# Mamba part: projections and dt chain of a batch begun two steps ahead, one log1p operation on ScalarE, rstd in PSUM

## The diff under test

Projections, silus, the dt chain and the squares of batch n+2 are now made in step n (those of batch n+1 before), and z of batch n+1. The silus of batch n+2 and of z of batch n+1 stand behind decay 9 of step n. VectorE's log1p of batch n+1 stands behind scan 9 and has three operations; the fourth, a scale and an offset, is done by ScalarE (`lead`) in the step before. rstd is written to the PSUM bank from which the logarithm was taken, and the norm reads it there. The gate of batch n-1, the norm of batch n+2 and the residual of batch n-1 stand between the scan and the product of states 0, 6 and 7. The softplus on GpSimd is spread behind states 11, 12 and 13. `u` and `mx` have two buffers each.

```diff
-    rstd = sb("rstd", [P, TOK], F32)
...
-    mx = sb("mx", [P, HALF, TOK], F32)
-    u = sb("u", [P, HALF, TOK], F32)
+    mx = [sb(f"mx{q}", [P, HALF, TOK], F32) for q in range(2)]
+    u = [sb(f"u{q}", [P, HALF, TOK], F32) for q in range(2)]
...
-    shifts = sb("shifts", [P, NQ], F32)
+    shifts = sb("shifts", [P, NQ + 1], F32)
...
             def bc_mm(n):
                 pe.wait_ge(s["silu"], n * 2 + 2)
+                if n >= 2 and new_layer(n - 2):
+                    pe.wait_ge(s["wdt"], (new_layer(n - 2) + 1) * 2)
...
+                more, far = n + 1 < STEPS, n + 2 < STEPS
                 return {
                     0: lambda: dx_mm(n),
-                    2: lambda: (bc_mm(n + 1), dt_mm(n + 1, 0)) if n + 1 < STEPS else None,
-                    3: lambda: dt_mm(n + 1, 1) if n + 1 < STEPS else None,
-                    4: lambda: z_mm(n + 1, 0) if n + 1 < STEPS else None,
-                    5: lambda: z_mm(n + 1, 1) if n + 1 < STEPS else None,
-                    6: lambda: out_mm(n - 1) if n else None,
-                    7: lambda: ms(n + 2) if n + 2 < STEPS else None,
-                    10: lambda: xi_mm(n + 2, 0) if n + 2 < STEPS else None,
-                    12: lambda: xi_mm(n + 2, 1) if n + 2 < STEPS else None,
+                    1: lambda: z_mm(n + 1, 0) if more else None,
+                    2: lambda: z_mm(n + 1, 1) if more else None,
+                    3: lambda: ms(n + 2) if far else None,
+                    4: lambda: out_mm(n - 1) if n else None,
+                    7: lambda: xi_mm(n + 2, 0) if far else None,
+                    8: lambda: xi_mm(n + 2, 1) if far else None,
+                    10: lambda: (bc_mm(n + 2), dt_mm(n + 2, 0)) if far else None,
+                    11: lambda: dt_mm(n + 2, 1) if far else None,
                 }
...
+            for n in range(2):
+                ms(n)
+                for h in range(HALF):
+                    xi_mm(n, h)
+                bc_mm(n)
+                for h in range(HALF):
+                    dt_mm(n, h)
+                if n == 0:
+                    for h in range(HALF):
+                        z_mm(n, h)
             for n in range(STEPS):
...
-                        pe.wait_ge(s["lnv"], n + 3)
-                        pe.wait_ge(s["res"], n)
+                        pe.wait_ge(s["silu"], (n + 2) * 2 + 2)
                         wdt_mm(new_layer(n))
...
-                after(act, s["hn"], n)
-                a(rstd[:], lnv[:], ACT.Exp, scale=-0.5).then_inc(s["rstd"], 1)
+                a(F[0][:, :TOK], lnv[:], ACT.Exp, scale=-0.5).then_inc(s["rstd"], 1)
...
             def spread(n, h):
                 if h == 0:
-                    after(act, s["dt"], n)
+                    after(act, s["dt"], n - 1)
                 act.wait_ge(s["dt_mm"], n * 2 + (h + 1))
                 bias = vec[layer(n) % 2][:, V_DTB + h:V_DTB + h + 1]
                 a(ab[:, h, :], F[1 - h][:, :TOK], ACT.Abs, bias=bias).then_inc(s["spread"], 1)
-                a(mx[:, h, :], F[1 - h][:, :TOK], ACT.Relu, bias=bias).then_inc(s["spread"], 1)
+                a(mx[n % 2][:, h, :], F[1 - h][:, :TOK], ACT.Relu, bias=bias).then_inc(s["spread"], 1)
 
             def decay_of_dt(n):
                 act.wait_ge(s["spread"], n * 4 + 4)
-                a(u[:], ab[:], ACT.Exp, scale=-1.0).then_inc(s["u"], 1)
-
-            def copy_z(n):
+                after(act, s["lp"], n - 1)
+                a(u[n % 2][:], ab[:], ACT.Exp, scale=-1.0).then_inc(s["u"], 1)
...
+            def copy_z(n, h):
                 after(act, s["yz"], n - 1)
-                for h in range(HALF):
-                    act.wait_ge(s["z_mm"], n * 2 + (h + 1))
-                    a(sz[n % 2][:, h, used(n):], F[1 - h][:, used(n):TOK], ACT.Copy).then_inc(s["zraw"], 1)
+                act.wait_ge(s["z_mm"], n * 2 + (h + 1))
+                a(sz[n % 2][:, h, used(n):], F[1 - h][:, used(n):TOK], ACT.Copy).then_inc(s["zraw"], 1)
...
             def squares(n, which):
                 act.wait_ge(s["u"], n + 1)
+                after(act, s["ratio"], n * (NQ - 1))
                 for i in which:
-                    a(sqr[i][:], u[:], ACT.Square, bias=shifts[:, i:i + 1]).then_inc(s["sqr"], 1)
+                    a(sqr[i][:], u[n % 2][:], ACT.Square, bias=shifts[:, i:i + 1]).then_inc(s["sqr"], 1)
+
+            def lead(n):
+                act.wait_ge(s["sqr"], n * NQ + NQ)
+                a(sqr[0][:], sqr[0][:], ACT.Identity, bias=shifts[:, NQ:NQ + 1], scale=LOG1P_LEAD).then_inc(s["lead"], 1)
...
-                    0: lambda: silus(n + 1 if more else None, n),
-                    2: lambda: (bc_ev(n + 1), spread(n + 1, 0)) if more else None,
-                    3: lambda: spread(n + 1, 1) if more else None,
-                    4: lambda: (decay_of_dt(n + 1), square(n + 2) if far else None) if more else None,
-                    5: lambda: copy_z(n + 1) if more else None,
-                    6: lambda: squares(n + 1, (0, 1)) if more else None,
-                    7: lambda: squares(n + 1, (2, 3)) if more else None,
-                    8: lambda: norm(n + 2) if far else None,
+                    0: lambda: square(n + 2) if far else None,
+                    1: lambda: copy_z(n + 1, 0) if more else None,
+                    2: lambda: copy_z(n + 1, 1) if more else None,
+                    3: lambda: norm(n + 2) if far else None,
+                    8: lambda: silus(n + 2 if far else None, n + 1) if more else None,
+                    10: lambda: (bc_ev(n + 2), spread(n + 2, 0)) if far else None,
+                    11: lambda: spread(n + 2, 1) if far else None,
+                    12: lambda: decay_of_dt(n + 2) if far else None,
+                    13: lambda: squares(n + 2, (0, 1)) if far else None,
+                    14: lambda: (squares(n + 2, (2, 3)), lead(n + 2)) if far else None,
                 }
...
+            for n in range(2):
+                square(n)
+                norm(n)
+                silus(n, n - 1 if n else None)
+                bc_ev(n)
+                spread(n, 0)
+                spread(n, 1)
+                decay_of_dt(n)
+                squares(n, range(NQ))
+                lead(n)
+                if n == 0:
+                    copy_z(n, 0)
+                    copy_z(n, 1)
...
-                v.scalar_tensor_tensor(hn[:, TAPS - 1:], hT[:, n % NB, :], vec[layer(n) % 2][:, V_NORM:V_NORM + 1], rstd[:],
+                v.scalar_tensor_tensor(hn[:, TAPS - 1:], hT[:, n % NB, :], vec[layer(n) % 2][:, V_NORM:V_NORM + 1],
+                                       F[0][:, :TOK],
                                        ALU.mult, ALU.mult).then_inc(s["hn"], 1)
...
+            def log1p(n):
+                dve.wait_ge(s["lead"], n + 1)
+                after(dve, s["lp"], n)
+                left = sqr[0]
+                for i in range(1, NQ):
+                    after(dve, s["ratio"], n * (NQ - 1) + i - 1)
+                    v.scalar_tensor_tensor(ratio[:], sqr[i][:], LOG1P[i][1], left[:], ALU.add,
+                                           ALU.mult).then_inc(s["ratio"], 1)
+                    left = ratio
...
                     0: lambda: gate(n - 1) if n else None,
-                    8: lambda: log1p(n + 1, (0, 1)) if more else None,
-                    9: lambda: log1p(n + 1, (2, 3)) if more else None,
-                    10: lambda: (normed(n + 2) if far else None, residual(n - 1) if n else None),
+                    6: lambda: normed(n + 2) if far else None,
+                    7: lambda: residual(n - 1) if n else None,
+                    9: lambda: log1p(n + 1) if more else None,
...
+                    if i in todo:
+                        todo[i]()
                     if i not in BY_POOL:
                         cmul(n, i)
-                    if i in todo:
-                        todo[i]()
...
+            def softplus(n, part):
+                if part == 0:
+                    gp.wait_ge(s["ratio"], (n + 1) * (NQ - 1))
+                    gp.tensor_tensor(lp[:], u[n % 2][:], ratio[:], ALU.mult).then_inc(s["lp"], 1)
+                elif part == 1:
+                    after(gp, s["dA"], (n - 1) * NS)
+                    gp.wait_ge(s["lp"], n + 1)
+                    gp.tensor_tensor(dt[n % 2][:], lp[:], mx[n % 2][:], ALU.add).then_inc(s["dt"], 1)
+                else:
+                    after(gp, s["dbu"], (n - 1) * NS)
+                    gp.wait_ge(s["dt"], n + 1)
+                    gp.tensor_tensor(dtx[n % 2][:], dt[n % 2][:], xi[n % 2][:], ALU.mult).then_inc(s["dtx"], 1)
...
-                    if i == 11 and n + 1 < STEPS:
-                        softplus(n + 1)
+                    if 11 <= i < 14 and n + 1 < STEPS:
+                        softplus(n + 1, i - 11)
```

(32 more changed lines are left out.)

## The computation

```python
def mamba_block(x, ip_w, cw, cb, xp_w, dtp_w, dtp_b, A_log, Dp, op_w):   # x is rmsnorm(h, norm_w)
    xz = jnp.einsum('bsd,ed->bse', x, ip_w)
    xi, z = jnp.split(xz, 2, axis=-1)
    conv = conv1d_causal_depthwise(xi, cw) + cb                 # 4 taps
    xi = jax.nn.silu(conv)
    xdbl = jnp.einsum('bse,fe->bsf', xi, xp_w)
    dt, Bm, Cm = jnp.split(xdbl, [DR_, DR_ + DS_], axis=-1)     # 8, 16, 16
    dt = jax.nn.softplus(jnp.einsum('bsr,er->bse', dt, dtp_w) + dtp_b)
    dA = jnp.exp(dt[..., None] * -jnp.exp(A_log))
    dBu = dt[..., None] * Bm[:, :, None, :] * xi[..., None]
    h = dA * h + dBu                                            # along the tokens, 16 states
    y = einsum('bes,bs->be', h, c) + xi * Dp
    y = y * jax.nn.silu(z)
    return jnp.einsum('bse,de->bsd', y, op_w)                   # added to the residual
```

## The kernel as it stood

| | before |
|---|---|
| median of 3 runs | 5171.46 us (5170.95 to 5176.84) |
| the profiled execution | 5173.23 us, span 5171.4 us |
| busy, share of the span | PE 85%, PEld 54%, DVE 73%, ACT 59%, POOL 58% |
| mean granted TensorE clock | 0.918 |

### Profiler output for the unedited kernel

How to read it: one execution, slowest core, us unless ns; L and a number is a source line. 1 busy time by engine, 2 the same in 40 slices (tenths; PEclk the granted TensorE clock), 3 DMA queues, 4 the chain that set the end, 5 groups by cost and what they waited for, 6 DMA issues and landing times. The chain is left out here.

```text
span 5171.4 us, 63769 instructions
## 1 busy us (share of the span) xinstructions
PE 4372.9 (85%) x18792; PEld 2767.3 (54%) x18792; DVE 3756.1 (73%) x4656; ACT 3034.9 (59%) x6956; POOL 2993.0 (58%) x2190
## 2 busy tenths in 40 slices
PE   6777777777777777777777799999999899999998
PEld 3444444444444444455444465666666456666663
DVE  5889898888888889888888564555556345555563
ACT  5656665666665566666666455666655356666553
POOL 4878777777887878788888233434433024443330
PEclk8888888888888888888888899999999999999999
DMA  4333333333333333333333000000000000000000
GB/s 154 118 112 119 123 123 126 113 123 123 122 123 123 108 123 123 118 123 126 126 123 123 17 0 15 1 1 1 0 7 0 17 15 0 0 0 0 7 0 17
DMA packets 88461, 360.91 MB, mean 70 GB/s; under 512 B 11424, under 2 KB 18496, under 8 KB 88224
## 3 DMA queue, kind: packets, MB, share of 16 engines
q1 hardware_dynamic: 88224, 358.23, 19.4%
HBM read 353.47 MB, written 4.72 MB: 69 GB/s over the span
## 5 line engine op out<-in xcount | busy, mean ns | idle before, releaser
L243 PE MATMUL banks<-st,ident 128*128 128x320 f32 (+1 forms) x4096 | 1315.4, 457 | 457.3 <-POOL st L547 353.8
L539 POOL TENSOR_TENSOR dbu<-dtx,Bb 128x640 f32<-128x640 f32 x1024 | 1547.5, 1545 | 0.1
L382 ACT ACTIVATE banks<-dt,aneg 128x320 f32<-128x320 f32 x2048 | 994.9, 521 | 872.4 <-DVE st L467 720.9
L459 DVE TENSOR_TENSOR_SCAN banks<-banks,dbu 128x641 f32<-128x641 f32 x768 | 1145.7, 1492 | 221.6 <-ACT banks L382 186.5
L243 PEld LDWEIGHTS banks<-st,ident 128*128 128x128 f32 x4096 | 811.9, 206 | 893.6 <-POOL st L547 444.2
L1242 POOL TENSOR_TENSOR pb_s<-pb_s,rc_s 128x512 f32<-128x512 f32 x512 | 521.4, 1039 | 794.8 <-DVE rc_s L1199 794.8
L1193 DVE TENSOR_REDUCE nmx_s<-banks 128x2 f32<-128x512 f32 x512 | 330.0, 686 | 537.6 <-PE banks L1021 537.6
L547 POOL TENSOR_TENSOR st<-st,Cb 128x640 f32<-128x640 f32 (+1 forms) x256 | 402.4, 1572 | 506.9 <-DVE st L459 506.9
L467 DVE TENSOR_TENSOR st<-banks,Cb 128x640 f32<-128x640 f32 (+1 forms) x768 | 609.1, 793 | 88.3 <-PE banks L243 0.9
L1136 ACT ACTIVATE pb_s<-banks,nmx_s 128x256 f32<-128x256 f32 x1024 | 470.9, 472 | 251.1 <-DVE nmx_s L1193 250.8
L205 PE MATMUL banks<-hn,wconv 128*128 128x320 f32 x1024 | 436.5, 588 | 118.1 <-DVE hn L436 118.1
(11 more groups left out here) (144 smaller groups left out, 6337.0 us busy)
## 6 DMA issues: line engine op xcount, KB each, us to landing
Bb<-scratch SPq DMA_DIRECT2D x256, 640.0 KB, 4.0
Cb<-scratch SPq DMA_DIRECT2D x256, 640.0 KB, 3.9
scratch<-bcf SPq DMA_DIRECT2D x64, 40.0 KB, 1.5
hT<-in_xT SPq DMA_DIRECT2D x1, 2048.0 KB, 9.1
cwb<-in_cw SPq DMA_DIRECT2D x8, 256.0 KB
out_xT<-hT SPq DMA_DIRECT2D x8, 256.0 KB, 2.1
wi<-in_wi SPq DMA_DIRECT2D x4, 256.0 KB
weights<-in_L_qT SPq DMA_DIRECT2D x1, 512.0 KB, 3.7
```

The costliest lines, as they stand in the source:

```text
L243: mm = pe.matmul(PY[:, h, used(n):TOK], ident[:], STH[i % RING][:, h, used(n):TOK], start=False, stop=(i == NS - 1))
L382: e = a(DAH[i % 2][:, h, :TOK], dt[n % 2][:, h, :], ACT.Exp, scale=aneg[layer(n) % 2][:, h, i:i + 1])
L459: v.tensor_tensor_scan(h, x, dbu[i % RING][:, :UNIT + TOK], 0.0, ALU.mult, ALU.add).then_inc(s["scan"], 1)
L539: gp.tensor_tensor(DBUH[i % RING][:, :, :TOK], dtx[n % 2][:], bcast(Bb[i // CHUNK][:, i % CHUNK, :], 1, HALF), ALU.mult).then_inc(s["dbu"], 1)
```

## A guess before measuring

VectorE was taken to set the mamba part's pace, busy 39.5 us of a 44.4 us step; 4.8 us a step less allowances of 1 and 0.8 left 3.0 us in 62 steps, 186 us: 4985 us, range 4905 to 5085.

## Measured

Change in run time: -2.8%.

The changed kernel takes 5027.17 us (5025.88 to 5029.44, four runs), against 5171.2 us: the ratio is 0.972, with a 95% interval of 0.9704 to 0.9737. All of it lies in the mamba part. VectorE's gates, one at each step's end, tell where: the first of the 64 starts at 116.70 us (106.64 before), the last at 2729.86 us (2872.75 before). So 63 steps became 152.9 us shorter and the start 10.1 us longer.

What follows compares the result with a forecast made beforehand.

Steps and rivals of the forecast that it cites:

- 4.8 us a step from VectorE's path: Mamba part: the first log1p operation, the norm's saving and the silu waits leave VectorE's path, 298 us at most.
- the first log1p operation: VectorE's step in the mamba part: this operation moves to ScalarE, taking off 57.7 us, 0.93 a step.
- the norm's shorter form: VectorE's norm, 1.44 us for 320 elements: with one operand from PSUM, about 0.98 us goes.
- waits behind the silu part: VectorE's scans wait 180.4 us, 2.9 a step, for ScalarE's decays behind the silu part; most would be covered.
- gave back 1.8: Losses allowed a step: 1 us for GpSimd's later softplus, 0.8 us for ScalarE's last decays.
- its 3.0: Net gain left per step in the mamba part: 3.0 us in 62 steps, 186 us.
- the cover: Silu part behind scan 9: VectorE's three log1p operations (3.6 us together) meanwhile cover most of the 2.9 us wait.
- the residual's row: The residual, of the norm's size and with an operand from PSUM, takes 0.46 us, against the norm's 1.44.
- The step that failed: Allowance for what comes back in each mamba step: 1 us on GpSimd and 0.8 us on ScalarE.
- 1 us on GpSimd: GpSimd, with some 4 us to spare, starts softplus one scan later, just ahead of the next step: 1 us allowed.
- 0.8 on ScalarE: ScalarE's dense second half-step (spread, exp, four squares, added operation) may hold the last decays for 0.8 us.
- The longer start: Start ahead of the mamba steps: it costs little beside the 186 us gain; no size given.

## Review

### Why the prediction was right in time and direction, and where its steps missed

The forecast was 4985 us with a range of 4905 to 5085; 5027 us came. It took 4.8 us a step from VectorE's path (0.93 for the first log1p operation, 0.98 for the norm's shorter form, 2.9 for waits behind the silu part) and gave back 1.8; measured by the mean step, 2.53 us remained of its 3.0.

**The main cause is that VectorE's own row got 2.4 us a step shorter while its waits, in sum, stayed: 3.3 us a step before, 3.2 after.** From the start of one operation to the start of the next, the norm gave 0.91 of the 2.4, the log1p operation that left 0.81, and the scans 0.64. Most of that last part is order alone: before, twelve scans of a step had their own product next and took 1.61 us from start to start; now the gate, the norm and the residual stand behind three of them, and with the norm or the residual there it is 1.38 to 1.40. The forecast has no such term; over 62 steps 0.64 us are some 40 us, an estimate, as the order was not tried by itself. Of the waits some 2.4 us went and 2.3 came back at other places, 1.5 of it at the gate. That 2.53 us came so near to 3.0 is in part luck: this unforecast gain made up for a part of what the waits gave less than forecast.

**The sum of the waits stayed because ScalarE's silu part and VectorE's log1p now lie beside each other.** Before, VectorE waited 1.70 us a step behind the silu part; now it does its three log1p operations (3.62 us) in that time and waits 0.66. Two runs bear it out. With log1p moved four states ahead, out of the silu part's time, the kernel took 5373.85 us, 346.7 more, and the wait behind the silu part grew from 0.66 to 6.17 us; this price also holds slower log1p operations and late projections, so it is more than the cover is worth. And with two of the three operations left out (in a form of the kernel that keeps TensorE busy), the time stayed: 4950 against 4956 us, as the wait grew by the 2.7 us that VectorE had been spared. The forecast had this step, but read all of the 2.9 us of waits as standing behind the silu part. Only 1.70 did, and 1.04 of that went. Another 1.07 stood behind the evacuation and spread of dt, for which ScalarE waited on TensorE; at the new place of the dt chain 0.12 of it is left. That was not the cover's doing: with log1p moved away it was 0.17. Why it went was not tried by itself.

**The norm's 0.98 us was read rightly from the residual's row, but not all of it reaches the end.** The norm went from 1.44 to 0.52 us. The trace of the kernel before shows why it was long: it was issued at 1560.73 us while a GpSimd operation ran until 1561.78, and ended 0.36 us behind it. The Trainium skill, "SBUF — State Buffer", section "Who interferes with whom", says that a VectorE instruction with two SBUF inputs contends with a GpSimd instruction that reads SBUF, over shared ports that only one of them holds at a time; the trace agrees, as with one operand in PSUM, alone in the kernel before, the norm took 0.54 us at the same place, beside the same GpSimd operation. But this alone made the kernel before only 22.6 us faster, of 55 us taken from VectorE: the scan two states on waited 1.03 us for GpSimd (0.29). And in the changed kernel, rstd put back in SBUF cost only 12.6 us, since between scan 6 and its product the norm meets just the end of a GpSimd operation (0.68 us). So the new place alone gives most of the norm's shortening, 0.76 of 0.92 us.

**The first log1p operation was worth less than was said, and in part through another path.** The forecast gave it 0.93 us a step, 57.7 us. Putting it back on VectorE cost 41.8 us, and it took 0.49 us there. It lengthens the chain from log1p over GpSimd's softplus to GpSimd's product of state 13: the gate's wait went from 1.51 to 2.23 us, and scan 14's for GpSimd from 0.08 to 0.75, while the waits for ScalarE fell by 1.07. So its price is some 0.4 us a step of VectorE's own time and 0.2 of lateness.

**The step that failed is what comes back.** The forecast put 1 us on GpSimd, with the softplus begun one scan later, and 0.8 on ScalarE. The softplus begins 5.2 us behind the start of scan 9, where it was 4.4, which is half a scan. Scans wait for GpSimd for 0.10 us a step; GpSimd's lateness shows at the gate instead, 1.51 us a step, and what makes it cost time is TensorE's clock. TensorE idles for 3.1 us ahead of state 13 (in the 9.5 us up to there, this idle time included, it was busy for 5.0), and then does the last three states' sums in 5.05 to 6.41 us where they take 3.5 at full clock: the granted clock was 0.54 in one such stretch, between 1.2 and 2.4 GHz but close to the lower level, and 0.67 in the median of 56 steps. The Trainium skill, "TensorE: Matmul & The Clock Gate", section "What's actually happening", tells of these two levels and that recent activity decides between them; the trace agrees. Filling the gap with matmuls of zero weights gave 3.52 us for the same sums, no wait at the gate and 4956 us: the slow clock at this one place costs the changed kernel 71 us. In the kernel before, the slow sums stood elsewhere: eight matmuls of a projection took 4.64 us behind an idle time where the next eight took 2.32, but their silus came only in the next step, and the gate waited for 1.4 us in all. ScalarE's dense half-step cost about what was forecast (0.48 at scan 0, 0.12 at scan 12); another 0.24 at scan 4, behind the copies of z, was not in the forecast. The longer start, which was called little, took 10.1 us.

The parts don't add up to the whole: undoing the norm's operand and the first log1p operation one at a time costs 54 us together, and undoing the cover more than everything gained. Each part's price depends on which engine is late after it. What the new place of gate and residual is worth was not tried by itself; the 0.54 us a step of the three places is read from the trace.

### What to carry to other kernels

When several engines take turns, place the long side work of one engine where another has side work of its own: what stands in the shadow is free, and shortening it gains nothing. Put short side work between an operation and the one that needs its result. Price a removed operation not by its length but by what waits behind its end, and expect a good part of it back as a wait elsewhere. Where a wait for TensorE is new, look at the granted clock behind its last idle time before moving work.

### What the runs showed of the hardware that was not expected

TensorE's clock fell behind an idle time of 3.1 us, and five added matmul calls of zero weights a step, 2.85 us of work for nothing, made the kernel 71 us faster. The same VectorE operation on 640 elements took 0.82 us where it began while GpSimd was idle and 1.40 on average right behind that, with GpSimd at work, up to 2.05 where GpSimd ran without a gap (the 4.11 us for two behind scan 5); GpSimd's product grew as well, from 1.53 to 1.97 us, where VectorE had begun first.
